# Two experts at a time on TensorE: column tiles for the up rests, row tiles for the down rests

## The chip, the cores and the metric

The kernel runs on one core of a Trainium2 chip. The metric is the device time of one execution in microseconds (us). A measurement of this kernel can tell a change from none at about 1%.

## What is computed

A block of 2,048 tokens (8 sequences of 256) with 256 features. Both branches read the layer-normalised input `xn`; the kernel's result is `x + attention * silu(ffn)`.

```
xn = layernorm(x)
s  = attention(layernorm(xn) * gamma + beta; qkv, o_proj) + xn      # causal, one head of 256
# mixture of experts on xn: E = 64 experts, inner width I = 176, K = 6 chosen per token
probs   = softmax(xn @ gate_w.T);  topk_w, topk_idx = top_k(probs, 6);  topk_w /= topk_w.sum()
h       = silu(einsum('th,eih->tei', xn, experts_w1))               # up:   256 -> 176
y       = einsum('tei,ehi->teh', h, experts_w2)                     # down: 176 -> 256
routed  = sum over the 6 chosen experts of topk_w * y
shared  = (silu(g) * u) @ shared_down.T        # g, u = split(xn @ shared_gate_up.T), width 352
out = x + s * silu(routed + shared)
```

All of it is float32.

## The kernel before

The program is written by hand: each engine has its own instruction stream, and all order between engines is by semaphores. It has three stages.

1. Routing (about 0 to 66 us of the profile): layer norm, gate, top 6, and for each expert a list of the tokens that chose it (`slot_token`, up to 256 slots for each expert and round; only round 0 runs with this input).
2. Experts (about 66 to 316 us). GpSimd gathers each expert's 256 token rows from DRAM (`xn_rows`) with two indirect DMAs of 128 rows (`gather_x`, L443). TensorE turns them (`transpose_x`, L1165), ScalarE evacuates them to `xg_t` (L574), and TensorE multiplies by the expert's `w1` (`up`). The inner width of 176 doesn't fit the 128 columns of the array, so it falls into a main part of 128 (L1176, 256 moving columns) and a rest of 48 (L1179). The rest's two halves of 128 slots stand in two column tiles of the array, at PSUM partitions 0 and 64. ScalarE takes the tanh of the whole bank (L577, 384 columns), VectorE forms the hidden values `(tanh + 1) * u` (`hidden`, L788), and TensorE multiplies by `w2` (`down`): for each half of the slots the main 128 rows (L1189) and then the rest (L1190), which is a product over all 128 rows against a `w2r_sb` that holds the 48 rows of the rest once at partition 0 and once at 64, and zeros elsewhere. VectorE evacuates `y` (L795), and SyncE stores the rows of two experts to DRAM (`store_y`, L328).
3. Attention and combination (316 us to the end): eight batches of one sequence each. GpSimd gathers the six `y` rows of each token (L502), VectorE adds them up with their weights (L963), and TensorE, ScalarE and VectorE do the attention and the shared expert.

In stage 2 weights, `xg` and `y_sb` have two buffers each (`c`); the two experts of a pair are `i` = 0 and 1. TensorE's order, in which `d` is the other buffer and T stands for `transpose_x`:

```
up(c,1,n)  T(d,0,n+1)  down(c,0,n)  up(d,0,n+1)  T(d,1,n+1)  down(c,1,n)
```

TensorE does each float32 product in two instructions, so a product shows as two MATMUL records. Between `hidden` and `y_evac` VectorE also works off the routing weights of one token tile for each four experts (`finish`, parts 0 and 1, L806 to L828), and in the first half a `bn_stats` (L870). Loads of weights wait for the `up` or `down` that last read their buffer (L313, L318), and stores for both `y_evac` (L326); all of these issue from SyncE in one order.

Of the kernel before, what the change touches and what calls it, by code (L numbers as in the profile page):

```python
# [32 lines left out]
ACT = mybir.ActivationFunctionType  # L33
AX_X = mybir.AxisListType.X

P = 128


def gated_moe_attention(nc, x, qkv_t, o_proj, gamma_beta, gate_t, w1_t, w2_main, w2_rest,
# [28 lines left out]
    with ExitStack() as ctx:  # L68
# [105 lines left out]
        w2r_sb = [sb(f"w2r_sb{c}", [2, 2, H]) for c in range(2)]  # L174
# [14 lines left out]
        hid = [room(0, 3 * P) for _ in range(2)]  # L189
        th = [room(0, 3 * P) for _ in range(2)]  # L190
# [42 lines left out]
        w1_in, w2_in, w2r_clear = sems("w1_in"), sems("w2_in"), sem("w2r_clear")  # L233
        up_done, th_ready, hid_ready, y_done, y_ready, y_stored = (sems(n) for n in ("up_done", "th_ready", "hid_ready", "y_done", "y_ready", "y_stored"))
# [69 lines left out]
        def _(sp):  # L304
# [11 lines left out]
            def load_w2(p, c, np):  # L316
                for i in range(2):
                    sp.wait_ge(y_done[i], np)  # L318
                sp.dma_start(w2_sb[c][:], w2_main[bass.ds(2 * p, 2), :, :].rearrange("o p d -> p o d")).then_inc(w2_in[c], 16)
                rest = w2_rest[bass.ds(2 * p, 2), :, :].rearrange("o p d -> p o d")  # L320
                sp.dma_start(w2r_sb[c][0:IR, :, 0, :], rest).then_inc(w2_in[c], 16)
                sp.dma_start(w2r_sb[c][64:64 + IR, :, 1, :], rest).then_inc(w2_in[c], 16)

            def store_y(p, c, np):
                for i in range(2):
                    sp.wait_ge(y_ready[i], np)  # L326
                rows = y_rows[bass.ds(2 * p * SLOTS, 2 * SLOTS), :].rearrange("(o t p) d -> p o t d", o=2, p=P)
                sp.dma_start(rows, y_sb[c][:]).then_inc(y_stored[c], 16)  # L328

            def first_weights(r):  # L330
                sp.wait_ge(w2r_clear, 2)
# [4 lines left out]
            def experts(r):  # L336
                n0 = r * (E // 2)
                with sp.Fori(0, E // 4 - 1) as j:
                    for c in range(2):
                        load_w1(2 * j + 2 + c, c, n0 + 2 * j + c + 1)  # L340
                        load_w2(2 * j + 2 + c, c, n0 + 2 * j + c + 1)
                        store_y(2 * j + c, c, n0 + 2 * j + c + 1)
                for c in range(2):
                    store_y(E // 2 - 2 + c, c, n0 + E // 2 - 1 + c)
# [34 lines left out]
        def _(pool):  # L379
# [55 lines left out]
            def gather_x(e, c, i, n):  # L435

                pool.wait_ge(xg_in[c][i], 32 * n)
                pool.tensor_copy(idx_sb[c][i][:], slot_token[:, :, bass.ds(e, 1)].rearrange("p h o -> p (h o)")).then_inc(idx_ready[c][i], 1)
                pool.wait_ge(idx_ready[c][i], n + 1)
                pool.wait_ge(xg_t_done[c][i], n)  # L440
                pool.sem_inc(gathers_begun, 1)
                for h in range(2):
                    pool.indirect_dma_start(xg[c][i][:, h, :], None, xn_rows,  # L443
                                            bass.IndirectOffsetOnAxis(ap=idx_sb[c][i][:, h:h + 1], axis=0)).then_inc(xg_in[c][i], 16)
# [61 lines left out]
            repeat(pool, 0, NB // 2, two_batches)  # L506
# [9 lines left out]
        def _(act):  # L516
# [54 lines left out]
            def expert(c, i, n, m):  # L571
                act.wait_ge(xg_t_done[c][i], m + 1)
                act.wait_ge(up_done[i], n)
                act.copy(xg_t[i][:].rearrange("p c s -> p (c s)"), bank[i][:]).then_inc(xg_t_ready[i], 1)  # L574
                act.wait_ge(up_done[i], n + 1)
                act.wait_ge(hid_ready[i], n)
                act.activation(th[i][:], bank[2 + i][:, 0:3 * P], ACT.Tanh, scale=0.5).then_inc(th_ready[i], 1)  # L577

            def experts(r):
                def four(j):  # L580
                    for c in range(2):
                        for i in range(2):
                            expert(c, i, r * (E // 2) + 2 * j + c, r * (E // 4) + j)

                repeat(act, r, E // 4, four)
# [791 lines left out]
```

## Time and profile before

| | us |
|---|---|
| median of 3 runs | 471.12 |
| lowest, highest run | 468.0, 471.38 |
| span of the profiled execution (first to last instruction) | 468.2 |
| TensorE busy in that span | 400.5 (86%) |
| GpSimd busy | 263.2 (56%) |
| VectorE busy | 282.0 (60%) |

Only the span is known of the profiled execution, not a time measured from outside. The three runs lie from 0.2 us below that span to 3.2 us above it, and their median 2.9 us above it.

A MATMUL record lasts longer than the space that it takes in the queue, because products overlap at their ends; so the cost of TensorE's work is read from start to start.

### The profile page before, as it was taken

The numbers are of one execution on the slowest core, as the hardware profiler recorded it, in microseconds if no ns is written. First come the engines' busy times: TensorE is split into PE (matmuls) and PEld (weight loads), VectorE is DVE, ScalarE is ACT, GpSimd is POOL, SyncE is SP. The second block draws the span as 40 slices with busy tenths as digits, with TensorE's granted clock in tenths as the row PEclk, the third lists the DMA queues.
The fourth block names the chain that finished last, engine by engine and source line by source line (L and its number), as shares of the span: only waits on it lengthen the run. The fifth ranks groups of instructions, "written<-read, shape, count | busy, mean of one in ns | idle before, by whom it ended". The sixth has DMA issues, their size and how long they took to land.

```text
span 468.2 us, 8583 instructions
## 1 busy us (share of the span) xinstructions
PE 400.5 (86%) x2385; PEld 324.8 (69%) x2385; DVE 282.0 (60%) x934; ACT 155.5 (33%) x308; POOL 263.2 (56%) x353
## 2 busy tenths in 40 slices
PE   0986679999999999999999999995999998899020
PEld 0975567777777777777877777774888877687010
DVE  6599961465555656475554545453189677668436
ACT  2658722222233222222332222234344433422000
POOL 4523326666555555555555555502777777777772
PEclk9997998999999999999999999999899999989655
DMA  8560003688878787787878787742333433433341
GB/s 274 206 196 12 2 24 94 214 251 259 261 235 267 237 264 236 245 263 232 264 233 276 225 262 246 212 132 70 110 95 92 124 112 89 123 109 101 107 121 59
DMA packets 59894, 81.13 MB, mean 173 GB/s; under 512 B 6656, under 2 KB 52448, under 8 KB 59872
## 3 DMA queue, kind: packets, MB, share of 16 engines
q1 hardware_dynamic: 48416, 50.38, 34.5%
q0 software_dynamic: 10752, 29.37, 21.4%
q10 hardware_dynamic: 704, 1.12, 0.7%
q8 instruction: 10, 0.16, 0.1%
q14 instruction: 12, 0.10, 0.1%
HBM read 59.87 MB, written 20.97 MB: 173 GB/s over the span
## 4 chain that ended last, share of the span: by engine, by line
PE 61%; POOL 13%; issue 11%; DVE 8%; DMA 4%; ACT 1%; POOLq 0%; DVEq 0%; ACTq 0%
PE bank L1176 12%; PE bank L1189 12%; PE bank L1190 12%; POOL space_a L502 12%; PE bank L1165 8%; PE bank L1179 8%; DMA space_a<-y_rows,yi_sb 2%; PE bank L1271 2%; DVE space_b L963 2%; PE bank L1112 2%; PE bank L1091 1%; DVE space_b L741 1%; DVE space_a L743 1%; PE bank L1122 1%; PE bank L1280 1%
## 5 line engine op out<-in xcount | busy, mean ns | idle before, releaser
L443 POOL DMA_INDIRECT space_a<-xn_rows,idx_sb x128 | 122.9, 960 | 97.2 <-PE bank L1165 61.0
L502 POOL DMA_INDIRECT space_a<-y_rows,yi_sb x96 | 101.1, 1054 | 33.9 <-issue 26.8
L577 ACT ACTIVATE space_a<-bank 128x384 f32<-128x384 f32 x64 | 31.4, 490 | 165.8 <-PE bank L1179 165.8
L795 DVE COPY space_a<-bank 128x512 f32<-128x512 f32 x64 | 44.2, 690 | 60.6 <-PE bank L1190 59.9
L1189 PE MATMUL bank<-w_sb,space_a 128*128 128x256 f32 x256 | 76.5, 381 | 0.0
L1190 PE MATMUL bank<-w2r_sb,space_a 128*128 128x256 f32 x256 | 76.2, 379 | 0.0
L1176 PE MATMUL bank<-space_a,w_sb 128*128 128x256 f32 x256 | 66.2, 381 | 0.7 <-issue 0.7
L788 DVE SCALAR_TENSOR_TENSOR space_a<-space_a,bank 128x384 f32<-128x384 f32 x64 | 35.3, 551 | 45.8 <-ACT space_a L577 43.2
L1176 PEld LDWEIGHTS bank<-space_a,w_sb 128*128 128x128 f32 x256 | 48.7, 191 | 7.4 <-issue 0.9
L1190 PEld LDWEIGHTS bank<-w2r_sb,space_a 128*128 128x128 f32 x256 | 48.7, 190 | 6.5
L963 DVE SCALAR_TENSOR_TENSOR space_b<-space_a,wk_sb,space_b 128x256 f32<-128x256 f32 x92 | 38.6, 478 | 15.9 <-DMA space_a<-y_rows,yi_sb 15.8
L1189 PEld LDWEIGHTS bank<-w_sb,space_a 128*128 128x128 f32 x256 | 43.8, 191 | 3.5 <-issue 0.2
L1112 PE MATMUL bank<-xn_t,up_sb 128*128 128x256 f32 (+3 forms) x192 | 44.7, 383 | 0.0
L1165 PE MATMUL bank<-ident,space_a 128*128 128x128 f32 x256 | 42.5, 289 | 1.2 <-DMA space_a<-xn_rows,idx_sb 1.2
L1179 PE MATMUL bank<-space_a,w_sb 128*48 128x128 f32 x512 | 41.7, 284 | 0.0
L574 ACT COPY space_a<-bank 128x512 f32<-128x512 f32 x64 | 37.5, 586 | 8.6 <-PE bank L1165 4.5
L1179 PEld LDWEIGHTS bank<-space_a,w_sb 128*48 128x48 f32 x512 | 25.2, 123 | 21.5 <-issue 21.5
L1112 PEld LDWEIGHTS bank<-xn_t,up_sb 128*128 128x128 f32 (+1 forms) x192 | 34.0, 181 | 6.5 <-DVE hs L700 0.2
L1165 PEld LDWEIGHTS bank<-ident,space_a 128*128 128x128 f32 x256 | 27.1, 141 | 13.5 <-issue 11.9
L1122 PE MATMUL bank<-down_sb,hs 128*128 128x256 f32 (+1 forms) x96 | 24.5, 409 | 4.8 <-DVE hs L700 4.7
L1122 PEld LDWEIGHTS bank<-down_sb,hs 128*128 128x128 f32 (+1 forms) x96 | 19.3, 206 | 9.2 <-DVE hs L700 6.4
L824 DVE SCALAR_TENSOR_TENSOR f_hit<-f_key,f_top,f_round_w 128x64 f32<-128x64 f32 x96 | 21.0, 280 | 0.0
(146 smaller groups left out, 494.1 us busy)
## 6 DMA issues: line engine op xcount, KB each, us to landing
y_rows<-space_a SPq DMA_DIRECT2D x32, 512.0 KB, 4.2
w_sb<-in_w_t SPq DMA_DIRECT2D x32, 352.0 KB, 4.8
w_sb<-in_w_main SPq DMA_DIRECT2D x32, 256.0 KB, 2.9
w2r_sb<-in_w_rest SPq DMA_DIRECT2D x64, 96.0 KB, 3.2
x_all<-in_x_rows SPq DMA_DIRECT2D x4, 512.0 KB, 9.1
xn_rows<-xn_all SPq DMA_DIRECT2D x4, 512.0 KB, 3.1
space_a<-xn_rows,idx_sb POOLq DMA_INDIRECT x128, 3.9
out_rows<-space_b SPq DMA_DIRECT2D x8, 256.0 KB, 2.2
```

Of the source, the lines that this page charges most:

```text
L443: pool.indirect_dma_start(xg[c][i][:, h, :], None, xn_rows, bass.IndirectOffsetOnAxis(ap=idx_sb[c][i][:, h:h + 1], axis=0)).then_inc(xg_in ...
L502: pool.indirect_dma_start(yg[i][:, s, k, :], None, y_rows, bass.IndirectOffsetOnAxis(ap=yi_sb[i][:, s, k:k + 1], axis=0)).then_inc(yg_in[i ...
L574: act.copy(xg_t[i][:].rearrange("p c s -> p (c s)"), bank[i][:]).then_inc(xg_t_ready[i], 1)
L795: dve.tensor_copy(y_sb[c][:, i, :, :].rearrange("p s d -> p (s d)"), bank[4 + i][:]).then_inc(y_ready[i], 1)
L963: dve.scalar_tensor_tensor(out=ffn[:, s, :], in0=yg[i][:, s, k, :], scalar=wk_sb[:, s, k:k + 1], in1=extra[:, 2 * b + s, :] if in_extra(b) ...
L1112: ins = pe.matmul(dst[0:SW[m], part * S:(part + 1) * S], up_sb[:, k, part * SI + m * P:part * SI + m * P + SW[m]], xn_t[:, k, bass.ds(b * ...
L1122: ins = pe.matmul(dst[:, s * H:(s + 1) * H], hs[0:SW[m], m, s * P:(s + 1) * P], down_sb[0:SW[m], m, :], start=m == 0, stop=m == SC - 1)
L1165: ins = pe.transpose(bank[i][:, k * SLOTS + h * P:k * SLOTS + (h + 1) * P], xg[c][i][:, h, k * P:(k + 1) * P], ident[:])
L1176: pe.matmul(bank[2 + i][:, 0:SLOTS], w1_sb[c][:, i, k, 0:P], xg_t[i][:, k, :], start=k == 0, stop=k == HC - 1)
L1179: ins = pe.matmul(bank[2 + i][64 * h:64 * h + IR, SLOTS:SLOTS + P], w1_sb[c][:, i, k, P:I], xg_t[i][:, k, h * P:(h + 1) * P], start=k == 0 ...
L1189: pe.matmul(bank[4 + i][:, h * H:(h + 1) * H], hid[i][:, h * P:(h + 1) * P], w2_sb[c][:, i, :], start=True, stop=False)
L1190: ins = pe.matmul(bank[4 + i][:, h * H:(h + 1) * H], hid[i][:, SLOTS:SLOTS + P], w2r_sb[c][:, i, h, :], start=False, stop=True)
```

## The change

The two experts of a pair are worked on together, and TensorE's order becomes `up(n)  T(n+1)  down(n)`, each for both experts.

- Up: the main parts of both experts, each into its own bank (2 and 3), then both rests into bank 3: expert 0 in the column tile at partition 0, expert 1 in that at partition 64, 256 moving columns each.
- ScalarE's tanh and VectorE's `hidden` take 256 columns for expert 0 (its main part) and 512 for expert 1 (its main part and both rests).
- Down: the main parts of both experts, then the rests with 48 rows each: expert 0 from partitions 0 to 47 and expert 1 from 64 to 111, alternating, into banks 4 and 5. The weights of the rest are no longer padded: `w2r_sb` has 256 columns in place of 512, each row is loaded once, and the clears of it and of bank 2 go.
- `y` of expert 0 is evacuated by ScalarE, that of expert 1 by VectorE.
- Slots are dealt so that a partition holds two neighbouring rows of `y`; the store writes pieces of 2 KB in place of 1 KB. `place_slots` reads its weights with a step for this.
- Round 0 is written out without loops on all engines. GpSimd then takes the row numbers straight from `slot_token` without a copy and a wait for it.

```diff
         def repeat(eng, r, count, body):
-            first = int(isinstance(r, int))
-            if first:
-                body(0)
-            with eng.Fori(first, count) as j:
-                body(j)
+            if isinstance(r, int):
+                for j in range(count):
+                    body(j)
+            else:
+                with eng.Fori(0, count) as j:
+                    body(j)
...
             def load_w2(p, c, np):
+                sp.wait_ge(y_done, np)
+                sp.dma_start(w2_sb[c][:], ...).then_inc(w2_in[c], 16)
                 for i in range(2):
-                    sp.wait_ge(y_done[i], np)
-                sp.dma_start(w2_sb[c][:], ...).then_inc(w2_in[c], 16)
-                rest = w2_rest[bass.ds(2 * p, 2), :, :].rearrange("o p d -> p o d")
-                sp.dma_start(w2r_sb[c][0:IR, :, 0, :], rest).then_inc(w2_in[c], 16)
-                sp.dma_start(w2r_sb[c][64:64 + IR, :, 1, :], rest).then_inc(w2_in[c], 16)
+                    sp.dma_start(w2r_sb[c][64 * i:64 * i + IR, :],
+                                 w2_rest[bass.ds(2 * p + i, 1), :, :].rearrange("o p d -> p (o d)")).then_inc(w2_in[c], 16)
...
             def gather_x(e, c, i, n):
-                pool.wait_ge(xg_in[c][i], 32 * n)
-                pool.tensor_copy(idx_sb[c][i][:], slot_token[:, :, bass.ds(e, 1)]...).then_inc(idx_ready[c][i], 1)
-                pool.wait_ge(idx_ready[c][i], n + 1)
-                pool.wait_ge(xg_t_done[c][i], n)
+                if not isinstance(n, int) or n > 0:
+                    pool.wait_ge(xg_in[c][i], 32 * n)
+                    pool.wait_ge(xg_t_done[c][i], n)
+                if isinstance(e, int):
+                    rows = [slot_token[:, h, e:e + 1] for h in range(2)]
...
+                def pair(n, c, m, m_next, last=False):          # ScalarE
+                    for i in range(2):
+                        tanh(i, n)
+                    if not last:
+                        for i in range(2):
+                            x_evac(1 - c, i, n + 1, m_next)
+                    y_evac(c, n, m)
...
                     for u in range(2):                          # VectorE
+                        n = n0 + 2 * t + u
+                        hidden(0, n)
                         if u:
                             finish(r, t, 0)
-                        hidden(1, n0 + 2 * t + u)
-                        y_evac(u, 0, n0 + 2 * t + u, m0 + t)
-                        if not (isinstance(t, int) and t == NT - 1 and u == 1):
-                            hidden(0, n0 + 2 * t + u + 1)
-                        y_evac(u, 1, n0 + 2 * t + u, m0 + t)
-                    finish(r, t, 1)
+                        hidden(1, n)
+                        if u:
+                            finish(r, t, 1)
+                        y_evac(u, n, m0 + t)
...
                                         partition_e[:], start=True, stop=True)   # place_slots, TensorE
-                                        spread[:, g, h * RA // 2:(h + 1) * RA // 2, :].rearrange("p a b -> p (a b)"),
+                                        spread[:, g, :, h::2],
...
+            def up(c, n, m):
+                pe.wait_ge(w1_in[c], 16 * (m + 1))
+                for i in range(2):
+                    pe.wait_ge(xg_t_ready[i], n + 1)
+                    pe.wait_ge(hid_ready[i], n)
+                    for k in range(HC):
+                        ins = pe.matmul(bank[2 + i][:, 0:SLOTS], w1_sb[c][:, i, k, 0:P], xg_t[i][:, k, :], ...)
+                    if i == 0:
+                        ins.then_inc(up_done[0], 1)
+                for k in range(HC):
+                    for i in range(2):
+                        ins = pe.matmul(bank[3][64 * i:64 * i + IR, SLOTS:2 * SLOTS], w1_sb[c][:, i, k, P:I],
+                                        xg_t[i][:, k, :], ...)
+                ins.then_inc(up_done[1], 1)
+
+            def down(c, n, m):
+                pe.wait_ge(w2_in[c], 48 * (m + 1))
+                for i in range(2):
+                    pe.wait_ge(hid_ready[i], n + 1)
+                    pe.wait_ge(y_ready[i], n)
+                    for h in range(2):
+                        pe.matmul(bank[4 + i][:, h * H:(h + 1) * H], hid[i][:, h * P:(h + 1) * P], w2_sb[c][:, i, :], ...)
+                for h in range(2):
+                    for i in range(2):
+                        ins = pe.matmul(bank[4 + i][:, h * H:(h + 1) * H], hid[1][64 * i:64 * i + IR, SLOTS + h * P:SLOTS + (h + 1) * P],
+                                        w2r_sb[c][64 * i:64 * i + IR, :], ...)
+                ins.then_inc(y_done, 1)
...
                 for i in range(2):                              # TensorE, end of stage 2
-                    pe.wait_ge(xg_t_ready[i], n0 + E // 2)
-                    pe.wait_ge(hid_ready[i], n0 + E // 2)
+                    pe.wait_ge(y_ready[i], n0 + E // 2)
```

## Rows read from the trace of the kernel before

**Rows 1.** Busy time, granted clock, DMA share and GB/s in the middle of stage 2.
```profile
140.00:170.00 30.00, 30.00 (x194) 23.83 (x193) 17.07 (x69) 8.58 (x17) 16.87 (x24) 1.00 0.79 248
```
**Rows 2.** The chain that ended last, by engine.
```profile
PE 61%; POOL 13%; issue 11%; DVE 8%; DMA 4%; ACT 1%; POOLq 0%; DVEq 0%; ACTq 0%
```
**Rows 3.** Timeline of TensorE, one expert (start, duration, line, form, count).
```profile
153.11 1.03 PE L1176 MATMUL bank<-space_a,w_sb 128*128 128x256 f32 x4
...
154.06 0.65 PE L1179 MATMUL bank<-space_a,w_sb 128*48 128x128 f32 x8
...
154.64 0.66 PE L1165 MATMUL bank<-ident,space_a 128*128 128x128 f32 x4
...
155.13 0.60 PE L1189 MATMUL bank<-w_sb,space_a 128*128 128x256 f32 x2
...
155.56 0.60 PE L1190 MATMUL bank<-w2r_sb,space_a 128*128 128x256 f32 x2
...
156.86 1.03 PE L1176 MATMUL bank<-space_a,w_sb 128*128 128x256 f32 x4
```
**Rows 4.** Timeline, the last expert's main up products.
```profile
310.75 1.03 PE L1176 MATMUL bank<-space_a,w_sb 128*128 128x256 f32 x4
```
**Rows 5.** Timeline of TensorE, 154.05 to 154.20 only.
```profile
154.06 0.32 PE L1179 MATMUL bank<-space_a,w_sb 128*48 128x128 f32 x2
```
**Rows 6.** Timeline, tanh, hidden and evacuation of y.
```profile
151.00 0.49 ACT L577 ACTIVATE space_a<-bank 128x384 f32<-128x384 f32 x1 [2.51 <-PE bank L1179]
...
151.52 0.55 DVE L788 SCALAR_TENSOR_TENSOR space_a<-space_a,bank 128x384 f32<-128x384 f32 x1 [1.28 <-ACT space_a L577]
...
153.31 0.69 DVE L795 COPY space_a<-bank 128x512 f32<-128x512 f32 x1 [1.23 <-PE bank L1190]
```
**Rows 7.** Timeline, first and last of finish part 0, then of part 1.
```profile
86.36 0.21 DVE L806 SCALAR_TENSOR_TENSOR f_w<-exp_all,chosen 128x64 f32<-128x64 f32 x1
...
87.21 0.23 DVE L815 TENSOR_TENSOR f_key<-f_k,expert_row 128x64 f32<-128x64 f32 x1
...
153.92 0.28 DVE L818 SCALAR_TENSOR_TENSOR f_round_w<-f_q,round_q,f_w 128x64 f32<-128x64 int32 x1
...
156.01 0.26 DVE L828 TENSOR_SCALAR weight<-f_wk,f_inv 128x6 f32 x1
```
**Rows 8.** Timeline of GpSimd, gathers early and in the middle of stage 2.
```profile
80.11 0.95 POOL L443 DMA_INDIRECT space_a<-xn_rows,idx_sb  x1 [0.30 <-issue]
...
82.07 0.97 POOL L443 DMA_INDIRECT space_a<-xn_rows,idx_sb  x1 [0.81 <-POOL idx_sb L438]
...
152.32 0.97 POOL L443 DMA_INDIRECT space_a<-xn_rows,idx_sb  x1 [1.33 <-PE bank L1165]
```
**Rows 9.** DMA issues (count, KB each, us to landing), and one DMA queue.
```profile
y_rows<-space_a SPq DMA_DIRECT2D x32, 512.0 KB, 4.2
...
space_a<-xn_rows,idx_sb POOLq DMA_INDIRECT x128, 3.9
...
q8 instruction: 10, 0.16, 0.1%
```
**Rows 10.** Timeline, start of the kernel and start of stage 2.
```profile
5.75 1.40 DVE L676 BATCH_NORM_STATS2 stats<-x_all 128x6 f32<-128x256 f32 x4 [1.37 <-DMA x_all<-in_x_rows]
...
63.33 0.55 PE L1154 MATMUL bank<-partition_e,own 128*128 128x8 f16 x16 [0.96 <-DVE own L844]
...
70.39 0.66 PE L1165 MATMUL bank<-ident,space_a 128*128 128x128 f32 x4 [1.22 <-DMA space_a<-xn_rows,idx_sb]
70.42 0.95 POOL L443 DMA_INDIRECT space_a<-xn_rows,idx_sb  x1 [0.30 <-issue]
```
**Rows 11.** Timeline, end of stage 2.
```profile
316.04 0.69 DVE L795 COPY space_a<-bank 128x512 f32<-128x512 f32 x1 [1.04 <-PE bank L1190]
...
317.66 0.63 PE L1262 MATMUL bank<-ident,space_a 128*128 128x128 f32 x4 [1.66 <-issue]
...
322.50 0.19 POOL L491 COPY yi_sb<-y_row 128x16 uint32<-128x16 uint32 x1 [21.28 <-SPq L365]
```

More of the change, by code:

```diff
@@ L337, in experts, with four @@
                 n0 = r * (E // 2)
-                with sp.Fori(0, E // 4 - 1) as j:
+                def four(j):
                     for c in range(2):
@@ L569, in _, with x_evac, tanh, y_evac @@
                 gate_tanh(1, (SC + m) % 2, m, bank[7 - m % 2])
[L571 removed]
+            def x_evac(c, i, n, m):
                 act.wait_ge(xg_t_done[c][i], m + 1)
[L573 removed]
+                act.wait_ge(up_done[1], n)
                 act.copy(xg_t[i][:].rearrange("p c s -> p (c s)"), bank[i][:]).then_inc(xg_t_ready[i], 1)
+            def tanh(i, n):
                 act.wait_ge(up_done[i], n + 1)
                 act.wait_ge(hid_ready[i], n)
[L577 to L585 removed]
+                act.activation(th[i][:], bank[2 + i][:, 0:(i + 1) * SLOTS], ACT.Tanh, scale=0.5).then_inc(th_ready[i], 1)
+            def y_evac(c, n, m):
+                act.wait_ge(y_done, n + 1)
+                act.wait_ge(y_stored[c], 16 * m)
+                act.copy(y_sb[c][:, 0, :, :].rearrange("p s d -> p (s d)"), bank[4][:]).then_inc(y_ready[0], 1)
+            def experts(r):
+                n0, m0 = r * (E // 2), r * (E // 4)
+                def pair(n, c, m, m_next, last=False):
[5 more added lines that the diff above has]
+                    y_evac(c, n, m)
+                def four(j):
+                    pair(n0 + 2 * j, 0, m0 + j, m0 + j)
+                    pair(n0 + 2 * j + 1, 1, m0 + j, m0 + j + 1)
+                for i in range(2):
+                    x_evac(0, i, n0, m0)
+                repeat(act, r, E // 4 - 1, four)
+                j = E // 4 - 1
+                pair(n0 + 2 * j, 0, m0 + j, m0 + j)
+                pair(n0 + 2 * j + 1, 1, m0 + j, None, last=True)
             def again(r):
@@ L850, in experts @@
                 n0, m0 = r * (E // 2), r * (E // 4)
-                hidden(0, n0)
                 if isinstance(r, int):
@@ L883, in experts @@
                     ins.then_inc(var2_ready, 1)
-                    with dve.Fori(NT // 2, NT - 1) as t:
+                    for t in range(NT // 2, NT):
                         four(t)
                 else:
-                    with dve.Fori(0, NT - 1) as t:
+                    with dve.Fori(0, NT) as t:
                         four(t)
-                four(NT - 1)
             def add_extra(r):
@@ L1210, in experts, with four @@
-                transpose_x(0, 0, n0, m0)
-                up(0, 0, n0, m0)
-                transpose_x(0, 1, n0, m0)
+                        transpose_x(1 - c, n + 1, m_next)
+                    down(c, n, m)
+                def four(j):
+                    pair(n0 + 2 * j, 0, m0 + j, m0 + j)
+                    pair(n0 + 2 * j + 1, 1, m0 + j, m0 + j + 1)
+                transpose_x(0, n0, m0)
                 if isinstance(r, int):
                     shared_down(1, bank[6])
-                def four(j):
-                    steps(j, 0)
-                    steps(j, 1)
```

104 lines of the change are left out of this document (43 added, 61 removed).

## The prediction, made before the changed kernel was run

> **What bounds the kernel now.** I read the chain of waits first: more than half of the span is TensorE's [rows 2]. Stage 2 is half of the kernel, and the busy table of a stretch in it shows TensorE busy for the whole 30 us, at the full of its two clock levels (granted clock 1.00, 2.4 GHz), while VectorE works 17 of 30 us, ScalarE 8.6, GpSimd 16.9, and the DMA engines are 79% busy at 248 GB/s [rows 1]. So what TensorE saves there comes off the time, until something else is late. The timeline of one expert gives its parts, start to start [rows 3]: main up 0.95 us, up rest 0.58, transposes 0.49, down 1.73; together 3.75. From this expert to the last are 42 experts in 157.64 us, 3.753 each [rows 3, 4]: nothing disturbs the rhythm, and the ends of the loop cost TensorE nothing that one can see. A pair costs 7.507 us.
>
> Two units follow. A record of the full array with 256 columns takes (156.86 - 155.56) / 6 = 0.2165 us; with 128 columns, half of it, 0.108. The eight records of the up rest (128 columns, 48 wide) would take 0.866 one after the other, yet they take 0.58: in a short window two of them fill 0.32 us together [rows 5], so the two column tiles run at the same time, four slots of 0.108 = 0.433. What is over is the price of going into column tiles and back: 0.95 - 0.866 = 0.084 ahead of it, 0.58 - 0.433 = 0.147 in it, 0.49 - 0.433 = 0.057 behind it: 0.29 us for each stay.
>
> **The change on TensorE, per pair.**
> - Up rest before: 2 x (0.433 + 0.29) = 1.45. After: eight records of 256 columns in two column tiles, four slots of 0.2165 = 0.866, and one stay of 0.29: 1.16. Saved 0.29; no column time is saved, as these tiles ran side by side before.
> - Down rest before: eight full records, 8 x 0.2165 = 1.73. After: eight records again, of 48 rows, with two row tiles taking turns. The trace has no row tiles, so I bound them. If two run at once as the column tiles do [rows 5]: 0.866 and a stay of 0.29, 1.16, saved 0.58. If they run one after the other: 1.73 + 0.29, lost 0.29. I take the first, as the nearest row is the same array split in two the other way; both ends stay for the range.
> - Main parts and transposes: unchanged in number.
>
> Saved per pair: 0.29 + 0.58 = 0.87, over 32 pairs 27.7 us; the period becomes 6.64 us. The number of stays in tiles is as before, two a pair.
>
> **What must stay hidden.**
> - The hidden values of expert 1. ScalarE starts its tanh 0.11 us after the transposes start (151.00, against 154.64 less one period of 3.753), takes 0.49 for 384 columns, so at most 0.65 for 512; VectorE follows after 0.03 and takes 0.69 for 512 columns, by the y copy [rows 3, 6]. They are there 1.5 us after the transposes start. TensorE spends 8 x 0.108 + 0.06 on the transposes and 0.866 on the down of expert 0, so it asks for them at 1.79, its weight load a little sooner. Cover: about 0.2 us. If it is gone, each 0.1 us costs 3.2 us over 32 pairs.
> - In every second pair VectorE does part 0 of `finish` (87.44 - 86.36 = 1.1 us) between the two `hidden`. Expert 0's main part is done 8 x 0.2165 and the way into the tiles (0.15) ahead of the last rests, 1.9 us; its tanh and hidden of 256 columns take under 1.05, so part 0 ends 0.3 us or so after the rests do, before the tanh of 512 columns. Part 1 (2.35 us) then runs beside the downs; y's copy waits for the last down anyway, some 4 us after the rests [rows 3, 7].
> - ScalarE's new y copy adds one copy a pair; ScalarE was busy 8.6 of 30 us [rows 1]. Behind it in its queue stands the next pair's tanh of expert 0, which has to wait for 0.95 us of up products anyway. Nothing.
> - GpSimd: a gather is 0.95 to 0.97 with 0.30 of issue; between experts stood the copy of the row numbers and a 0.81 wait for it [rows 8]. Without them four gathers take about 4 x 1.27 = 5.1 us a pair, below 6.64. In the middle of the stage GpSimd was waiting for TensorE [rows 8], so this saves nothing by itself; with copy and wait it would have been 6.45, close to the new period.
> - DMA: a pair moves 512 (tokens) + 352 + 256 + 192 (weights) + 512 KB (y), 1,824 KB in 7.507 us, 249 GB/s as the table says; after, the rests are 96 KB: 1,728 KB in 6.64 us, 266 GB/s. At 0.79 for 248 that is a share of 0.85, less what the 2 KB pieces save. Landings take about 4 us [rows 9], and each buffer has more than one period of 6.6 to be refilled. The queue of SyncE keeps its order: w1, w2, y. Hidden.
> - Unrolled code must be fetched. The fetch queue shows 10 packets of 16 KB in 0.1% of the 16 engines' time, 0.75 us each [rows 9]. A dozen more for TensorE; none before had a gap in the rhythm. I take 0; if TensorE had to sit through every one, it would cost 9 us.
>
> **Edges.** The clears that go lie ahead of VectorE's first statistics, which waited 1.37 us for x: nothing. Sixteen weight loads with a step, 0.55 us now, add 0 to 0.5 [rows 10]. At the start of stage 2 TensorE now needs the gathers of both experts of the first pair ahead of its first up, where before it did one expert's up in between. The fourth gather was issued at 70.42 and the first two let TensorE start at 70.39 [rows 10]; without the copies the fourth goes out about 1.5 us sooner and lands by 73. Then transposes, the shared expert's down and both ups follow: even, give or take 1 us. The last pair has no transposes to cover its hidden values: about 0.6 us of stall. At the end of the stage TensorE now waits for y's copy (0.69 us and its start) ahead of its 1.66 us into stage 3, while GpSimd waits for the store as before [rows 11]: up to 0.9 us, and the chain goes over TensorE there. Edges together: +1.8 us.
>
> Sum: -27.7 + 1.8 = -26 us. Against the profile's own span 468.2 - 26 = 442; the runs' median lies 2.9 above that span, so **445 us**.
>
> **Rivals.**
> 1. The row tiles overlap only in part (weight loads of 128 columns for two tiles in one slot are tighter than those of 48 columns). Halfway between the bounds is 0.43 a pair, 14 us: 459. For: nothing of the kind is in the trace. Against: full-array records keep to 0.2165 with loads of 128 columns ahead of each [rows 3].
>    The Trainium skill gives 3.07 times for four row tiles (TensorE: Matmul & The Clock Gate, Measured speedup vs the span model), 77% of full. An estimate by that page: 0.866 / 0.77 = 1.12 us, 8 us more over all pairs, 453. No run here shows it yet.
> 2. The hidden values come late in every second pair, because part 0 of `finish` holds VectorE: at most 1.1 us in 16 pairs, 17 us: 462. For: the cover is thin. Against: the count above.
> 3. The tiles don't run side by side (the change doesn't do what it says): nothing is saved, the edges stay, 473.
> 4. Slower: alternating between row tiles exposes each record's whole length, 0.38 us in place of 0.2165 (a MATMUL with 256 columns lasts 0.60 for two, 0.38 for one [rows 3]). Then a pair's down rest takes 8 x 0.38 + 0.29 = 3.3 against 1.73, 1.6 - 0.29 = 1.3 us lost, 42 us: 514. It decides from a record spacing of 0.21 us on average, where 32 pairs give back no more than the edges take. Against: the column tiles alternate too and show nothing of it.
>
> **How the numbers follow.** Forecast, full overlap, 438 to 450: 0.70. Rival 1: 0.09. Rival 2: 0.06. Rival 3: 0.07. Rival 4: 0.05. The rest, 0.03, below 438: tiles with less than 0.29 a stay. 1% is 4.7 us, and a measurement of this kernel hardly tells less from no change. So faster by over 1%: 0.70 + 0.09 + 0.06 + 0.03 = 0.88; within 1%: 0.07; slower: 0.05. The range takes in the forecast with the fetch bound and rivals 1 and 2: 437 to 462.
>
> **What would show it.** Eight records of the down rest in about 0.87 us, in twos; from one pair's first up to the next 6.64 us; TensorE busy all the time at 1.00; DMA share some 0.85; GpSimd still waiting for TensorE. Wrong would be: records of the rest 0.2165 apart one by one, gaps in TensorE ahead of the down of expert 1 (hidden values), at regular distances (code), or ahead of the transposes (gathers).

## The result: faster by 4.5%, and where the time went

The changed kernel takes 448.57 us (median of 4 runs, 446.87 to 449.8) beside 470.2 us of the kernel before; the ratio is 0.955, 95% interval 0.950 to 0.960. Measured again beside the other experiments it took 449.51 us, ratio 0.960 (0.957 to 0.963). Forecast were 445 us and a range of 437 to 462. The medians are 21.6 and 19.3 us below those of the kernel before, where the sum had said 26. The profiled execution, the fastest of the first four runs (446.87 us), has a span of 444.8 us, 23.4 less than before.

The busy table of the changed kernel for the same stretch as in rows 1. Its columns are the stretch, its length, the busy time and (in brackets) the instructions of TensorE, of its weight loads, of VectorE, ScalarE and GpSimd, then TensorE's granted clock, the share of the DMA engines and GB/s:

```profile
140.00:170.00 30.00, 30.00 (x178) 21.41 (x176) 17.15 (x76) 11.46 (x22) 17.34 (x19) 1.00 0.83 260
```

Against [rows 1]: TensorE is still busy for all 30 us at a granted clock of 1.00, so it is still the bound; the DMA engines went from 79% at 248 GB/s to 83% at 260. One pair of experts in the timeline:

```profile
151.06 1.09 PE L1191 MATMUL bank<-ident,space_a 128*128 128x128 f32 x8
151.17 0.60 ACT L588 ACTIVATE space_a<-bank 128x512 f32<-128x512 f32 x1 [1.49 <-PE bank L1208]
...
151.80 0.69 DVE L815 SCALAR_TENSOR_TENSOR space_a<-space_a,bank 128x512 f32<-128x512 f32 x1 [0.73 <-ACT space_a L588]
...
151.99 1.89 PE L1220 MATMUL bank<-w_sb,space_a 128*128 128x256 f32 x8
...
152.49 0.94 POOL L450 DMA_INDIRECT space_a<-xn_rows,slot_token  x1 [2.05 <-issue]
...
153.73 0.97 POOL L450 DMA_INDIRECT space_a<-xn_rows,slot_token  x1 [0.30 <-issue]
...
153.81 1.13 PE L1224 MATMUL bank<-w2r_sb,space_a 48*128 48x256 f32 x8
...
154.87 1.99 PE L1203 MATMUL bank<-space_a,w_sb 128*128 128x256 f32 x8
...
156.79 1.07 PE L1208 MATMUL bank<-space_a,w_sb 128*48 128x256 f32 x8
...
157.80 1.09 PE L1191 MATMUL bank<-ident,space_a 128*128 128x128 f32 x8
...
158.73 1.89 PE L1220 MATMUL bank<-w_sb,space_a 128*128 128x256 f32 x8
```

Start to start, with the transposes first: 0.93 transposes, 1.82 main down, 1.06 down rest, 1.92 main up, 1.01 up rest: a period of 6.74 us where two experts took 7.507 [rows 3, 4]. The eight records of the down rest, at 0.2165 each, would take 1.73 one by one. They take 1.06. Two short windows of TensorE's timeline show how: the first two records fill 0.49 us together, where two in a row fill 0.60 [rows 3], and the next begin at 154.13:

```profile
153.81 0.49 PE L1224 MATMUL bank<-w2r_sb,space_a 48*128 48x256 f32 x2
```
```profile
154.13 0.60 PE L1224 MATMUL bank<-w2r_sb,space_a 48*128 48x256 f32 x4
```

So the two row tiles do run at the same time, as the column tiles did in [rows 5].

The end of stage 2 looks otherwise than before. The timeline of the changed kernel there, and then the branch that skips the later rounds (source line 273; duration in ns, and its start), first of the changed kernel and then of the kernel before:

```profile
287.39 1.13 PE L1220 MATMUL bank<-w_sb,space_a 128*128 128x256 f32 x4 [0.36 <-DVE space_a L815]
...
288.45 1.13 PE L1224 MATMUL bank<-w2r_sb,space_a 48*128 48x256 f32 x8
...
289.63 0.59 ACT L593 COPY space_a<-bank 128x512 f32<-128x512 f32 x1 [3.02 <-PE bank L1224]
...
295.04 1.09 PE L1287 MATMUL bank<-ident,space_a 128*128 128x128 f32 x4 [5.46 <-issue]
...
296.06 0.20 POOL L498 COPY yi_sb<-y_row 128x16 uint32<-128x16 uint32 x1 [20.17 <-SPq L367]
```
```profile
L273 PEldq COMPARE_BRANCH  x1: 4407/4407/4407, 290.5 to 290.5; - x1
```
```profile
L273 PEldq COMPARE_BRANCH  x1: 3669/3669/3669, 313.8 to 313.8; - x1
```

Before, TensorE's sequencer reached the branch at 313.8, while its last products were still running; it was through 1.5 us after they ended at 316.0, and the transposes of stage 3 began at 317.66 [rows 11]. In the changed kernel the wait for the copy of y stands in front of the branch, which therefore starts at 290.5, after the copy, and takes 4.4 us in which TensorE has nothing to do. Its granted clock is lower afterwards. The busy table of 13 us from about the end of the last products, of the changed kernel and of the kernel before:

```profile
289.00:302.00 13.00, 6.43 (x22) 4.73 (x19) 1.07 (x5) 4.24 (x8) 4.14 (x5) 0.61 0.23 75
```
```profile
316.00:329.00 13.00, 7.38 (x36) 5.91 (x37) 4.22 (x23) 5.06 (x12) 4.42 (x6) 0.97 0.24 73
```

The span splits at the first transposes of stage 2 (70.39 in [rows 10], now 68.45) and at the start of the last copy of y (316.04 in [rows 11], now 289.63):

```profile
68.45 0.66 PE L1191 MATMUL bank<-ident,space_a 128*128 128x128 f32 x4 [0.74 <-DMA space_a<-xn_rows,slot_token]
```

| stretch | before, us | changed, us | difference |
|---|---|---|---|
| up to the first transposes | 70.39 | 68.45 | -1.9 |
| from there to the copy of the last y | 245.65 | 221.18 | -24.5 |
| from there to the end | 152.2 | 155.2 | +3.0 |

The first line can't be put down to the change: in the profiles of the nine experiments, whose code up to there is nearly the same, the first transposes come anywhere from 68.9 to 72.1 us. The other two lines compare one profile with one. In e6, the same kernel once more, they are 222.8 and 154.3 us. Behind the last copy of y, the five profiles with the wait ahead of the branch (the changed kernel, e2, e3, e6, e7) have 153.6 to 155.2 us, 154.5 on average, and the five without it (the kernel before, e1, e4, e5, e8) 151.8 to 153.4, 152.5 on average. The gain in stage 2 is that of the period, 32 x (7.507 - 6.742) = 24.5. What is to be explained is these 24.5 us, 3 less than the 27.7 of the sum, and some 2 us lost behind stage 2.

### The profile page after: what moved, and what is told of

It reads as the page before. It is cut to its first block, busy times and chain, and to the rows that moved or that the text cites. A ratio compares the mean times of both kernels' runs of the same rounds, so it can differ in the third digit from the quotient of the medians.

```text
span 444.8 us, 7105 instructions
## 1 busy us (share of the span) xinstructions
PE 376.9 (85%) x2129; PEld 288.9 (65%) x2129; DVE 258.0 (58%) x899; ACT 170.8 (38%) x340; POOL 252.8 (57%) x289
## 3 DMA queue, kind: packets, MB, share of 16 engines
q10 hardware_dynamic: 704, 1.12, 0.7%
## 4 chain that ended last, share of the span: by engine, by line
PE 64%; issue 10%; POOL 10%; DVE 10%; DMA 3%; ACT 2%; POOLq 0%; DVEq 0%; ACTq 0%
PE bank L1203 14%; PE bank L1220 12%; POOL space_a L509 9%; PE bank L1224 8%; PE bank L1191 7%; PE bank L1208 7%; PE bank L1137 4%; PE bank L1296 3%; PE bank L1147 2%; PE bank L1305 2%; PE bank L1315 1%; DVE space_b L768 1%; DVE space_a L770 1%; DMA space_a<-y_rows,yi_sb 1%; DVE space_b L988 1%
## 5 line engine op out<-in xcount | busy, mean ns | idle before, releaser
L450 POOL DMA_INDIRECT space_a<-xn_rows,slot_token x128 | 121.6, 950 | 101.3 <-issue 100.7
L815 DVE SCALAR_TENSOR_TENSOR space_a<-space_a,bank 128x256 f32<-128x256 f32 x64 | 35.4, 554 | 56.5 <-ACT space_a L588 55.6
L1220 PE MATMUL bank<-w_sb,space_a 128*128 128x256 f32 x256 | 60.9, 380 | 0.4 <-DVE space_a L815 0.4
L588 ACT ACTIVATE space_a<-bank 128x256 f32<-128x256 f32 x64 | 31.4, 491 | 65.0 <-PE bank L1208 47.7
L822 DVE COPY space_a<-bank 128x512 f32<-128x512 f32 x32 | 22.1, 692 | 44.8 <-PE bank L1224 44.8
L593 ACT COPY space_a<-bank 128x512 f32<-128x512 f32 x32 | 18.8, 586 | 70.2 <-PE bank L1224 70.2
L1224 PE MATMUL bank<-w2r_sb,space_a 48*128 48x256 f32 x256 | 36.3, 402 | 0.0
L583 ACT COPY space_a<-bank 128x512 f32<-128x512 f32 x64 | 34.5, 589 | 3.0 <-PE bank L1191 3.0
L1208 PE MATMUL bank<-space_a,w_sb 128*48 128x256 f32 x256 | 34.3, 389 | 0.0
L1224 PEld LDWEIGHTS bank<-w2r_sb,space_a 48*128 48x128 f32 x256 | 22.0, 186 | 12.0 <-issue 10.6
L1208 PEld LDWEIGHTS bank<-space_a,w_sb 128*48 128x48 f32 x256 | 13.8, 122 | 16.1 <-issue 10.6
```

Source lines behind the costliest of these rows:

```text
L450: pool.indirect_dma_start(xg[c][i][:, h, :], None, xn_rows, bass.IndirectOffsetOnAxis(ap=rows[h], axis=0)).then_inc(xg_in[c][i], 16)
L815: dve.scalar_tensor_tensor(out=hid[i][:], in0=th[i][:], scalar=1.0, in1=bank[2 + i][:, 0:(i + 1) * SLOTS], op0=ALU.add, op1=ALU.mult).then ...
L1208: ins = pe.matmul(bank[3][64 * i:64 * i + IR, SLOTS:2 * SLOTS], w1_sb[c][:, i, k, P:I], xg_t[i][:, k, :], start=k == 0, stop=k == HC - 1, ...
L1220: pe.matmul(bank[4 + i][:, h * H:(h + 1) * H], hid[i][:, h * P:(h + 1) * P], w2_sb[c][:, i, :], start=h == 0, stop=False, skip_group_check ...
L1224: ins = pe.matmul(bank[4 + i][:, h * H:(h + 1) * H], hid[1][64 * i:64 * i + IR, SLOTS + h * P:SLOTS + (h + 1) * P], w2r_sb[c][64 * i:64 * ...
```

## The experiments

All times are medians of 4 to 6 runs; each ratio is to runs of the kernel before on the same chip. "The changed kernel" means 448.57 and 449.51 us (e6).

| run | us | ratio, 95% interval | period of a pair, us |
|---|---|---|---|
| e1 wait behind the branch | 446.05 | 0.951 (0.947 to 0.955) | 6.742 |
| e2 rests first | 446.11 | 0.950 (0.945 to 0.954) | 6.59 and 6.72 |
| e3 row tiles undone | 462.75 | 0.985 (0.981 to 0.989) | 7.207 |
| e4 loops again | 446.65 | 0.953 (0.949 to 0.956) | 6.742 |
| e5 e1 + e2 + finish moved | 443.35 | 0.946 (0.943 to 0.948) | 6.596 |
| e6 changed kernel again | 449.51 | 0.960 (0.957 to 0.963) | 6.742 |
| e7 y in 1 KB pieces | 448.64 | 0.958 (0.955 to 0.961) | 6.742 |
| e8 e5, TensorE in a loop | 442.74 | 0.945 (0.941 to 0.948) | 6.596 |
| e9 e8, first z sooner | 441.1 | 0.940 (0.937 to 0.943) | 6.596 |

**e3: the row tiles alone undone.**

```diff
+            for i in range(2):
+                dve.memset(w2r_sb[i][:], 0.0).then_inc(w2r_clear, 1)   # zeros outside the expert's 48 rows
...
-                        ins = pe.matmul(bank[4 + i][...], hid[1][64 * i:64 * i + IR, SLOTS + h * P:SLOTS + (h + 1) * P],
-                                        w2r_sb[c][64 * i:64 * i + IR, :], ...)
+                        ins = pe.matmul(bank[4 + i][...], hid[1][:, SLOTS + h * P:SLOTS + (h + 1) * P],
+                                        w2r_sb[c][:, i, :], ...)
```

> The changed kernel with the row tiles alone undone: the down rest of each expert is a product over all 128 rows against weights padded with zeros, eight full records a pair one after the other, as before the change; everything else (order, merged up rests, split copies, unrolled code) stays. Theory 1 (two row tiles run at once and pay 0.40 us a pair): the down rests take 1.73 in place of 0.866 + 0.40, the period becomes 7.21, and the time rises by 15 us against the changed kernel, to about 463. The other 9 us or so of the gain stay, from one stay in column tiles in place of two. Rival (the row tiles bring little, and the gain comes from the merged order and the unrolled code): the time rises by less than 6 us.

The timeline of TensorE in e3:

```profile
152.76 1.89 PE L1223 MATMUL bank<-w_sb,space_a 128*128 128x256 f32 x8
154.49 1.89 PE L1227 MATMUL bank<-w2r_sb,space_a 128*128 128x256 f32 x8
156.22 1.89 PE L1206 MATMUL bank<-space_a,w_sb 128*128 128x256 f32 x8
```

The down rest (L1227) takes 1.73 us again, and the period is 7.207, as theory 1 had it. Over 32 pairs that is 14.9 us of TensorE; the measured time rose by 13 to 14. So of the 24.5 us in stage 2 the row tiles bring some 15, and what is left, (7.507 - 7.207) x 32 = 9.6, is one stay in column tiles a pair instead of two (0.29 x 32 = 9.3).

**e4: loops again.**

```diff
-            if isinstance(r, int):
-                for j in range(count):
-                    body(j)
-            else:
-                with eng.Fori(0, count) as j:
-                    body(j)
+            first = int(isinstance(r, int))
+            if first:
+                body(0)
+            with eng.Fori(first, count) as j:
+                body(j)
...
```

> The changed kernel with round 0 in loops again on all engines (first pass written out, the rest looped, as before the change); GpSimd then copies the row numbers and waits for the copy in all passes but the first. Theory 1 (the unrolled code gives TensorE nothing, and GpSimd's 6.45 us a pair with the copies just fits under a period of 6.74): period 6.74, time within 1.5 us of the changed kernel's. Rival 1 (GpSimd or the loops become late): period 6.8 to 7.2, time up by 2 to 15 us. Rival 2 (fetching the unrolled code costs TensorE something): the time falls by 2 us or more, or the branch at the end of stage 2 is shorter than 4.4 us by over 1 us.

The busy table of e4, a copy of row numbers and the gather behind it in its timeline, its branch, and the first transposes of stage 3:

```profile
140.00:170.00 30.00, 30.00 (x177) 21.48 (x177) 16.98 (x79) 11.08 (x22) 19.04 (x27) 1.00 0.88 265
```
```profile
155.65 0.19 POOL L444 COPY idx_sb<-slot_token 128x2 uint32 x1
156.63 0.97 POOL L449 DMA_INDIRECT space_a<-xn_rows,idx_sb  x1 [0.79 <-POOL idx_sb L444]
```
```profile
L273 PEldq COMPARE_BRANCH  x1: 452/452/452, 290.9 to 290.9; - x1
```
```profile
291.80 0.95 PE L1286 MATMUL bank<-ident,space_a 128*128 128x128 f32 x4 [1.76 <-ACT space_a L627]
```

The period is the changed kernel's to the nanosecond: written-out code gives TensorE nothing in the stage, and GpSimd, with the copies, fits under it. By the medians e4 is 1.9 to 2.9 us faster than the changed kernel; its ratio lies clear of e6's but not of the first measurement's. What differs in the traces is the branch, 0.45 us in place of 4.4, and with it TensorE's start in stage 3, 1.7 us after the last copy of y in place of 5.4. This is the second half of rival 2. Fetching did cost something, at one place only.

The transfers of code say what the branch waits for. One queue of the page (q8) moves blocks of 16 KB; it is TensorE's, as it moves 18 blocks with TensorE written out (e5) and 9 with TensorE alone in a loop (e8). In each of the ten profiles in which the branch takes 2.1 us or more, one such block comes in beside it, and the branch ends 1.2 to 1.5 us after that block has landed: in the changed kernel the block starts at 292.53 and takes 0.93 us, and the branch ends at 294.88. In e4 the block came from 286.84 to 287.77, over 3 us ahead of the branch. So the branch lasts as long as its code is late; no experiment moved the block alone, and what sets when it is fetched stays open.

**e1: the wait behind the branch.**

```diff
-                for i in range(2):                              # end of experts(r), ahead of the branch
-                    pe.wait_ge(y_ready[i], n0 + E // 2)
+                if not isinstance(r, int):
+                    for i in range(2):
+                        pe.wait_ge(y_ready[i], n0 + E // 2)
...
             scores_of(0)
+            for i in range(2):
+                pe.wait_ge(y_ready[i], E // 2)
             batches(batch, pe)
```

> The changed kernel with one edit: TensorE's two waits for the evacuated y at the end of stage 2 stand behind its first products of stage 3 (after the scores of batch 0, ahead of the first product that writes banks 4 and 5) and no longer ahead of the branch that skips the later rounds. In the changed kernel that branch took 4.41 us and began only after the copy of y, so TensorE's first transposes of stage 3 came 5.6 us after its last down product; before, a branch of 3.67 us had begun 2.2 us ahead of the last product's end, and they came 1.7 us after it. Theory 1 (the branch must not stand behind the wait, and stage 3 begins on TensorE): the transposes come 2 to 3.5 us after the last down product, and the time falls by 2 to 3 us against the changed kernel, to about 446. Rival (stage 3 is set by the store of y and the first gather of GpSimd): TensorE starts sooner, but the time is within 0.7 us of the changed kernel's.

Branch and first transposes of stage 3 in e1:

```profile
L273 PEldq COMPARE_BRANCH  x1: 3811/3811/3811, 288.4 to 288.4; - x1
```
```profile
292.36 0.63 PE L1288 MATMUL bank<-ident,space_a 128*128 128x128 f32 x4 [1.84 <-ACT space_a L628]
```

The branch is nearly as long as before but starts 2.1 us ahead of the copy of y (290.56 in e1), beside the last products. It ends at 292.19, just ahead of what the line names as the end of TensorE's wait: ScalarE's normalisation of batch 0 (L628). The transposes come 1.8 us after the copy's start, where the changed kernel had 5.4. From that start to the end it is 151.8 us, against 155.2. By the medians the time fell by 2.5 to 3.5 us, as theory 1 had it. Not all of this need be the wait's: GpSimd's first gather of y, too, came sooner, 5.75 us after the copy in place of 7.49, and over all profiles this ranges from 5.2 to 7.5. With that equal (6.84 in e7 with the wait, 6.81 in e4 without it) the end comes 154.8 and 153.4 us after the copy, about 1.5 apart. The rival is out all the same, for inputs as they are here: in the changed kernel and in e1 the chain that ended last runs over TensorE's first products of stage 3, not over GpSimd's first gathers. With TensorE so late, stage 3 did begin on TensorE.

The wait hid one more delay. Before, ScalarE had no copies of y and normalised batch 0 beside the last products. Now it does this behind its last copy of y. ScalarE's line in the kernel before (whose last copy starts at 316.04) and in the changed kernel (289.63):

```profile
312.79 1.09 ACT L598 ACTIVATE space_a<-xn_all,shift,rstd 128x256 f32<-128x256 f32 x2
```
```profile
290.19 1.09 ACT L628 ACTIVATE space_a<-xn_all,shift,rstd 128x256 f32<-128x256 f32 x2
```

**e2: rests first.**

```diff
...
+                for k in range(HC):
+                    for i in range(2):
+                        pe.matmul(bank[3][64 * i:64 * i + IR, SLOTS:2 * SLOTS], w1_sb[c][:, i, k, P:I], xg_t[i][:, k, :], ...)
...
                 for i in range(2):
                     for k in range(HC):
                         ins = pe.matmul(bank[2 + i][:, 0:SLOTS], w1_sb[c][:, i, k, 0:P], xg_t[i][:, k, :], ...)
+                    ins.then_inc(up_done[i], 1)
-                for k in range(HC):
-                    for i in range(2):
-                        ins = pe.matmul(bank[3][64 * i:64 * i + IR, SLOTS:2 * SLOTS], ...)
```

> The changed kernel with up's two parts in the other order: rests (column tiles) first, main parts after. So the down rests (row tiles) of one pair stand next to the up rests (column tiles) of the next, and TensorE changes its tiling three times a pair, not four. The changed kernel's stays cost 0.28 us a pair for the column tiles and 0.40 for the row tiles by the start times of its records. Theory 1 (each change of the tiling costs the exposed weight load and the drain, some 0.15 to 0.2 us, wherever it leads): the period falls from 6.74 to about 6.59, the time by 4 to 6 us. Rival (the price hangs on each kind of tile, or a change from row to column tiles costs as much as two): period 6.70 to 6.80, time within 1.5 us of the changed kernel's.

Neither: the pairs take 6.59 and 6.72 us in turn. Timeline of e2 in a pair of the longer kind, and the line of the waits that it goes with (total us, times, longest):

```profile
153.38 1.04 PE L1191 MATMUL bank<-ident,space_a 128*128 128x128 f32 x8
...
153.58 0.60 ACT L588 ACTIVATE space_a<-bank 128x512 f32<-128x512 f32 x1 [0.48 <-PE bank L1209]
...
154.26 2.02 PE L1221 MATMUL bank<-w_sb,space_a 128*128 128x256 f32 x8
154.27 0.23 DVE L842 TENSOR_TENSOR f_key<-f_k,expert_row 128x64 f32<-128x64 f32 x1
154.41 0.68 DVE L815 SCALAR_TENSOR_TENSOR space_a<-space_a,bank 128x512 f32<-128x512 f32 x1
...
156.21 1.14 PE L1225 MATMUL bank<-w2r_sb,space_a 48*128 48x256 f32 x8
```
```profile
PEld bank L1221 <- DVE space_a L815: 4.7, 16, 0.8
```

The weight loads of main down wait 4.7 / 16 = 0.29 us on average; in the timeline main down takes 1.95 start to start, 0.13 more than its 1.82. VectorE begins the hidden values of expert 1 (L815) only at 154.41, behind the last instruction of `finish` part 0 (L842), though the tanh was ready about 0.2 us sooner (153.58 + 0.60). That is rival 2 of the prediction, brought out by e2, where the cover is thinner: the tanh starts 0.20 us after the transposes in place of 0.11, and the transposes take 0.88 us in place of 0.93. The other pairs show what the change of order is worth: 6.742 - 6.59 = 0.15 us.

**e5: e1 and e2 together, and `finish` moved.**

```diff
                         hidden(0, n)
-                        if u:
-                            finish(r, t, 0)
                         hidden(1, n)
                         if u:
+                            finish(r, t, 0)
                             finish(r, t, 1)
```

> The changed kernel with three edits: TensorE's waits for y behind its first products of stage 3 (as in e1), up's rests ahead of its main parts (as in e2), and both parts of finish on VectorE behind the second hidden. In e2 the pairs without finish took 6.59 us and those with it 6.72, because part 0 held VectorE for about 0.2 us when the tanh of expert 1 was ready, and TensorE waited for the hidden values in 16 pairs. Theory 1 (e2's missing half is that wait): all pairs take 6.59, no wait of TensorE for the hidden values but in the last pair, stage 2 is 4.7 us shorter than the changed kernel's, and the time about 7 us below the changed kernel's, near 441. Rival (the wait comes from the shorter cover alone, whatever VectorE does in between): period stays at 6.65, the time 4 to 5 us below the changed kernel's.

Timeline of TensorE in e5:

```profile
153.99 1.89 PE L1220 MATMUL bank<-w_sb,space_a 128*128 128x256 f32 x8
155.82 1.13 PE L1224 MATMUL bank<-w2r_sb,space_a 48*128 48x256 f32 x8
156.88 1.07 PE L1203 MATMUL bank<-space_a,w_sb 128*48 128x256 f32 x8
157.88 1.99 PE L1208 MATMUL bank<-space_a,w_sb 128*128 128x256 f32 x8
159.71 1.04 PE L1190 MATMUL bank<-ident,space_a 128*128 128x128 f32 x8
160.59 0.60 PE L1220 MATMUL bank<-w_sb,space_a 128*128 128x256 f32 x2
```

6.60 us, now in pairs of both kinds; only two pairs in the middle of the stage, beside VectorE's 16 `bn_aggr`, take 0.03 and 0.08 more. So the wait came from VectorE's order, not from the shorter cover alone. The time is 6.2 us below the changed kernel's on the same chip, near the 7 of theory 1; the period gives 4.7 of them. The move has a price in the last pair: both parts of `finish` now stand ahead of VectorE's last copy of y, which starts 0.75 us after the last product ends, in place of 0.05 in the changed kernel.

**e6: the changed kernel again.**

> The changed kernel itself, unchanged, on the chip and beside the runs of the kernel before that the other three have, as the measure for them. Period 6.74, branch of over 3.5 us behind the copy of y, time 447 to 449, ratio 0.953 to 0.956.

Time and ratio a little above what was expected, the period as expected, the branch 3.4 us, just under it.

**e7: y in pieces of 1 KB.**

```diff
-                rows = y_rows[...].rearrange("(o p t) d -> p o (t d)", o=2, p=P)
-                sp.dma_start(rows, y_sb[c].rearrange("p o t d -> p o (t d)")).then_inc(y_stored[c], 16)
+                rows = y_rows[...].rearrange("(o t p) d -> p o t d", o=2, p=P)
+                sp.dma_start(rows, y_sb[c][:]).then_inc(y_stored[c], 16)
...
-                                        spread[:, g, :, h::2],
+                                        spread[:, g, h * RA // 2:(h + 1) * RA // 2, :].rearrange("p a b -> p (a b)"),
```

> The changed kernel with the storage of y alone undone: slots are dealt to partitions as before, the store writes pieces of 1 KB, and place_slots reads its weights without a step. Theory 1 (transfers are covered): period 6.74, DMA share up from 0.83 to 0.85 or more in the middle of stage 2, time within 1.5 us of the changed kernel's. Rival (the last store of y, on which the first gather of stage 3 waits, is slower in 1 KB pieces, and that is on the path): the first gather of y rows comes over 0.7 us later after the last down product than the changed kernel's 7.9 us, and the time rises by 1 us or more.

Busy table of e7:

```profile
140.00:170.00 30.00, 30.00 (x178) 21.46 (x177) 17.23 (x80) 11.25 (x22) 17.60 (x19) 1.00 0.82 266
```

Same period, same time, and the share of the DMA engines, expected at 0.85 or more, is not higher than the changed kernel's. The first gather of stage 3 comes 6.8 us after the last copy of y, between the 7.5 of the changed kernel's first profile and the 6.5 of e6. The pieces of 2 KB bring nothing that can be measured here.

**e8 and e9: what is late next.** e8 is e5 with TensorE alone in a loop again. e9 puts ScalarE's normalisation of batch 0 ahead of its last copy of y:

```diff
                     for i in range(2):
                         tanh(i, n)
...
+                    if first_round:                  # ScalarE, last pair of round 0
+                        act.wait_ge(shift2_ready, 1)
+                        z_of(0)
                     y_evac(c, n, m)
...
-            act.wait_ge(shift2_ready, 1)             # ScalarE, start of stage 3
-            z_of(0)
```

> e5 with TensorE's part of round 0 alone in a loop again; the other engines stay written out. In e4 the branch at the end of stage 2 took 0.45 us, in the written-out kernels 3.8 to 4.4, in the kernel before (looped) 3.67. Theory 1 (the branch waits for code to be fetched, and a loop leaves the fetcher time to have the code behind it): branch under 1 us, first transposes of stage 3 within 1.5 us of the last down product's start plus 0.4, time up to 1.5 us below e5's. Rival (its length depends on where the code falls, not on the loop): branch of 3 us or more, time as e5's within 0.7 us.

> e8 with ScalarE's normalisation of batch 0 (two instructions, 1.09 us) ahead of its last copy of y and no longer behind it. In e1, e4, e5 and e8 the first transposes of stage 3 waited for it, 1.8 us after TensorE's last product, not for the branch. It holds for inputs that need round 0 alone, like this one; later rounds would use the same buffers. Theory 1 (the start of stage 3 on TensorE is on the path as far as GpSimd's first gather isn't): the transposes come 0.5 to 1.5 us after the last product's end, and the time falls by 0.5 to 2 us against e8, to about 441.5. Rival (by now the store of y and the first gather set the end): the transposes come sooner, the time stays within 0.7 us of e8's 442.7.

The branch of e8, then from e9 the first transposes of stage 3, GpSimd's first gather of y, and the piece of the chain that ended last ahead of it:

```profile
L273 PEldq COMPARE_BRANCH  x1: 2104/2104/2104, 285.0 to 285.0; - x1
```
```profile
288.14 0.63 PE L1294 MATMUL bank<-ident,space_a 128*128 128x128 f32 x4 [0.36 <-issue]
...
293.70 1.10 POOL L509 DMA_INDIRECT space_a<-y_rows,yi_sb  x1 [0.86 <-POOL yi_sb L498]
```
```profile
289.29 2.85 DMA y_rows<-space_a
```

e8: the branch takes 2.1 us, between theory and rival, and e8 and e5 can't be told apart. In both the branch is over before ScalarE's normalisation, for which the transposes wait, has ended. A loop on TensorE alone does not bring the branch to e4's 0.45 us: the block of code starts 0.27 us ahead of the branch in e8, in the written-out kernels and the kernel before 1.0 to 2.1 us behind its start. e9 is 1.6 us faster than e8 by the medians, but their intervals overlap; what its trace shows is that the transposes follow the last product within 0.4 us. Its chain no longer begins stage 3 on TensorE but on `finish`, VectorE's late copy, the store of y and GpSimd's gathers. As written, e9 holds only for inputs that need round 0 alone, as its expectation says; e5 and e8 keep the waits for later rounds, and beat both kernels.

## Why the prediction was right, point by point

- **The row tiles run side by side** (forecast, 0.70): right. Two records fill 0.49 us, and e3 gives back what they save. Rivals 1, 3 and 4 are out.
- **The price of a stay** is the term that was mis-sized. The prediction gave row tiles the 0.29 us of the column tiles. For the column tiles it still holds: 1.01 - 0.866 = 0.144, with 0.084 ahead and 0.93 - 0.866 = 0.064 behind, 0.29. The row tiles cost 1.82 - 1.732 = 0.088 ahead, 1.06 - 0.866 = 0.194 inside, and 1.92 - 1.732 - 0.084 = 0.104 behind: 0.39. Hence 6.74 us in place of 6.64, over 32 pairs 3.2 us: all that stage 2 fell short of the sum. Rows fit a cause: the loads of weights last 0.186 us in the row tiles (128 columns) and 0.122 in the column tiles (48), and it is the first spacing in the row tiles that is longer. That the load makes the difference is argued, not shown.
  The page that the prediction drew on (the Trainium skill, TensorE: Matmul & The Clock Gate, Measured speedup vs the span model) gives 3.07 times for four row tiles. The estimate from it was 1.12 us for the down rest's records with the price of a stay on top, 8 us more in all. The trace does not bear out these 8 us: the down rest takes 1.06 us with the way in, and without the way in it is at full overlap.
- **The hidden values stay covered:** right for the changed kernel. They are there at 152.49, and TensorE needs them at 151.99 + 0.87 = 152.86. The cover is 0.37 us, not 0.2. That part 0 of `finish` threatens it (rival 2) was right as a mechanism; e2 shows it at 0.13 us in 16 pairs.
- **GpSimd, transfers, unrolled code in the stage:** right. GpSimd sits idle for 2.05 us before the gather at 152.49; the profile names no releaser there, but by the code the gather waits for the transposes, and their last record ends 0.34 us ahead of it (151.06 + 1.09). The DMA share is 0.83 (forecast 0.85), and TensorE has no gap. e4 and e7 show the unrolling and the pieces of 2 KB to be worth nothing in the stage.
- **The edges:** the stall of the last pair was right: its second four products of main down begin at 287.39 and not at 285.90 + 0.866, 0.62 us late, of which some 0.1 is the way out of the column tiles (forecast 0.6). The end of the stage was wrong: 0.9 us was put on the wait for y, and it cost about 2 (1.5 to 3.4, depending on which profiles are compared). The prediction knew the 1.66 us into stage 3 but took them for a step that follows the wait, and didn't ask what they were: the tail of a branch of 3.67 us that the products had covered. The wait takes this cover away. This is the question that the prediction asked of other waits (what is queued behind the waiting instruction) and not of this one. ScalarE's new copy of y was put at nothing, too; at the end of the stage it holds up the normalisation of batch 0, which the wait still hid.
- **Readings that were off, without weight:** a block of code was put at 0.75 us, from a share rounded to 0.1%; in the trace the blocks of the kernel before take 0.9 to 1.5 us, and the changed kernel has eight more of them, not a dozen. The 2.9 us between span and time were in part scatter: the runs on record with a span of their own lie 1.7 to 2.1 us above it.

The two misses, 3.2 and about 1 us, account for most of what the saving of 26 us fell short of by the first medians (21.6); what e6 adds to this (19.3) is under 1% of the time. That 445 came as near as it did owes some luck to its base: with 1.9 us between span and time, the same sum gives 444.

## What to carry to other kernels

Small products can share TensorE in two row tiles as well as in two column tiles, at full overlap; the price is paid for each change of the tiling, so put parts with tiles next to each other and count the changes, not the parts. When an engine's last wait of a stage is moved or added, look at what its sequencer does behind it: a branch over a long piece of code took up to 4.4 us here, hidden as long as the engine still had work queued. Where work off the path stands between two links of a chain, as `finish` between the two `hidden`, it should stand behind the second; the slack it eats shows only when the chain gets shorter.

## What the runs showed of the hardware that was not expected

- Going straight from row tiles to column tiles costs no more than going to the full array: in e5 the 6.60 us hold 6.06 us of records (28 x 0.2165) and 0.54 of three changes, in the changed kernel 6.74 hold 0.68 of four.
- One and the same branch took from 0.45 to 4.4 us of TensorE's sequencer; where it took 2.1 or more, it ended 1.2 to 1.5 us after a block of 16 KB of code had landed.
- In the 13 us from the end of stage 2 the granted clock of TensorE was 0.61 in the changed kernel, which was without work for 5.5 us there, and 0.50, the lower of its levels (1.2 GHz), from 295 to 298; it was 0.97 in the kernel before, with 1.7 us without work. The gap alone doesn't settle it: e4, with 1.8 us, had 0.74, as much as e6 with 4.4.
